# The last attention's VectorE order: a group's maximum right behind its bias, the neighbour's inversion and division after it

### What is the reference?

```python
def _L3_xattn_ref(query, key, value, attention_mask, Wq, Wk, Wv, Wo):
    ...
    q = split_heads(query, Wq, Lq)
    k = split_heads(key, Wk, Lk)
    v = split_heads(value, Wv, Lk)
    scores = jnp.einsum('bhqd,bhkd->bhqk', q, k) / jnp.sqrt(jnp.float32(D_HEAD))
    scores = jnp.where(causal[None, None], NEG_INF, scores)
    scores = jnp.where(key_valid, scores, NEG_INF)
    attn = jax.nn.softmax(scores, axis=-1)
    ctx = jnp.einsum('bhqk,bhkd->bhqd', attn, v)
    ...
    return ctx @ Wo.T
```

### What was edited?

In the last attention (n == 3) VectorE's program for one group is reordered. Before: bias, inversion of the neighbouring group, maximum, division of the neighbouring group. After: bias, maximum, inversion, division. The instructions, their operands and their waits are the same; a wait moves with its instruction.

```diff
                     if n == 3:
-                        if weights:
-                            invert(*before)
                         after(v, use)
                         v.tensor_reduce(mx[:, g, :], raw, AX_X, ALU.max, negate=True).then_inc(sem(f"max{n}"), 1)
                         if weights:
+                            invert(*before)
                             divide(*before)
                         return
```

### What did one profiled run look like?

One profiled execution on the slowest core, in us unless ns is written; L12 is line 12 of the kernel. 1 busy time (PEld: TensorE's weight loads), 2 busy tenths in 40 slices (PEclk: granted clock), 3 DMA queues, 4 the chain that ended last, 5 costly groups with the idle time before them and its releaser, 6 DMA issues.

```text
span 796.1 us, 14333 instructions
## 1 busy us (share of the span) xinstructions
PE 713.6 (90%) x4844; PEld 619.0 (78%) x4844; DVE 422.0 (53%) x1301; ACT 348.0 (44%) x876; POOL 162.8 (20%) x194
## 2 busy tenths in 40 slices
PE   5999999889799999769998889999867887799998
PEld 5899998669688888558986779999845554699997
DVE  4877777736766567854355631212457678211112
ACT  1344444530155555434420144443367786344432
POOL 6333333100200000221202131211032144212110
PEclk9999999989999999988996579999979898699999
DMA  7600000031000000001100000110000000001100
GB/s 250 178 1 2 1 0 1 0 106 34 14 1 1 2 0 0 1 1 27 40 8 14 0 1 27 53 41 26 1 0 1 1 13 2 0 27 53 49 18 27
DMA packets 22339, 20.38 MB, mean 26 GB/s; under 512 B 7572, under 2 KB 17045, under 8 KB 22293
## 3 DMA queue, kind: packets, MB, share of 16 engines
q1 hardware_dynamic: 20821, 17.69, 7.4%
q10 hardware_dynamic: 1472, 2.10, 0.9%
HBM read 19.25 MB, written 0.52 MB: 25 GB/s over the span
## 4 chain that ended last, share of the span: by engine, by line
PE 73%; DVE 14%; ACT 7%; issue 3%; POOL 1%; DMA 1%; SPq 0%; DVEq 0%; POOLq 0%; ACTq 0%
PE bank L1156 21%; PE bank L637 9%; PE bank L698 5%; PE bank L1136 5%; PE bank L648 5%; PE bank L1137 5%; PE bank L1138 5%; PE bank L692 4%; PE bank L684 3%; PE bank L628 3%; ACT pr L884 3%; DVE xn L457 2%; DVE pr L786 2%; DVE stats L435 2%; PE bank L578 1%
## 5 line engine op out<-in xcount | busy, mean ns | idle before, releaser
L1156 PEld LDWEIGHTS bank<-we,hT 128*128 128x128 f32 x1536 | 180.1, 193 | 4.5 <-DMA we<-in_L_experts 0.7
L1156 PE MATMUL bank<-we,hT 128*128 128x128 f32 x1536 | 180.5, 276 | 0.5 <-DMA we<-in_L_experts 0.5
L1325 DVE SCALAR_TENSOR_TENSOR x<-bank,r_cb,x 128x128 f32<-128x128 f32 x256 | 72.1, 344 | 204.6 <-PE bank L1156 204.4
L1227 ACT ACTIVATE hT<-bank,we 128x512 f32<-128x512 f32 x160 | 107.8, 688 | 133.6 <-PE bank L1138 133.5
L450 POOL TENSOR_TENSOR rstd<-ve,exponent 128x1 f32<-128x1 f32 (+1 forms) x56 | 34.6, 617 | 300.9 <-DVE ve L440 300.9
L897 ACT ACTIVATE pT<-bank 77x512 f32<-77x512 f32 x96 | 56.4, 588 | 62.6 <-PE bank L692 62.2
L692 PE MATMUL bank<-ident,pr 128*77 128x128 f32 x384 | 61.4, 285 | 13.7 <-DVE pr L786 13.6
L1136 PE MATMUL bank<-tokens_high,w_high 128*128 128x512 f32 x160 | 69.5, 434 | 1.6 <-issue 1.6
L692 PEld LDWEIGHTS bank<-ident,pr 128*77 128x77 f32 x384 | 47.0, 154 | 30.2 <-issue 20.6
L698 PE MATMUL bank<-pT,va 77*128 77x256 f32 x256 | 67.1, 384 | 0.7 <-ACT oT L903 0.6
L1137 PE MATMUL bank<-tokens_low,w_high 128*128 128x512 f32 x160 | 65.5, 410 | 0.0
(11 more groups left out here) (196 smaller groups left out, 1165.4 us busy)
## 6 DMA issues: line engine op xcount, KB each, us to landing
we<-in_L_experts SPq DMA_DIRECT2D x32, 256.0 KB, 2.7
we<-in_L_experts SPq DMA_DIRECT2D x24, 128.0 KB, 2.1
x<-in_x SPq DMA_DIRECT2D x2, 256.0 KB, 3.1
L0q<-in_L_xattn_Wq SPq DMA_DIRECT2D x1, 512.0 KB, 6.2
L0qs<-in_L_xattn_Wq_swapped SPq DMA_DIRECT2D x1, 512.0 KB, 6.9
L0k<-in_L_xattn_Wk SPq DMA_DIRECT2D x1, 512.0 KB, 7.2
L0ks<-in_L_xattn_Wk_swapped SPq DMA_DIRECT2D x1, 512.0 KB, 7.6
L0v<-in_L_xattn_Wv SPq DMA_DIRECT2D x1, 512.0 KB, 8.2
```

The costliest lines, as they stand in the source:

```text
L1156: last = nc.tensor.matmul(bank[:, t * D:(t + 1) * D], h[:, nb, t * S:(t + 1) * S], we[n][j][:, offset + nb * D:offset + (nb + 1) * D], sta ...
L1227: nc.scalar.activation(hT[q % 2][:, nb, :], bank[:, :], func, bias=we[n][j][:, at:at + 1])\
L1325: last = v.scalar_tensor_tensor(x[:, tile, :], bank[:, t * D:(t + 1) * D], s3["cb"][:, tile, bass.ds(2 * i + j, 1)], x[:, tile, :], ALU.mu ...
```

### How fast was the old version?

| | us |
|---|---|
| median of 3 runs | 800.23 (796.8 to 800.85) |
| the profiled execution's own time | 798.24 |
| its span | 796.1 |
| PE busy in the span | 713.6 (90%) |
| DVE busy | 422.0 (53%) |
| ACT busy | 348.0 (44%) |
| POOL busy | 162.8 (20%) |

### Did it help?

Run time stayed within half a per cent, up by 0.45%.

With the change the kernel takes 802.84 us (median of 20 runs, 796.59 to 805.68); before, beside it, 799.65 us (20 runs, 796.78 to 801.34). The ratio is 1.0045, with a 95% interval of 1.0029 to 1.0061: slower by about 3.6 us (3.2 us by the medians). The profiled execution took 805.27 us, its span is 803.1 us.

What follows compares the result with a forecast made beforehand. ScalarE and TensorE were taken to share the limit, joined once in a step by GpSimd. Shorter waits and an unchanged chain through the stretched division summed to 0 to 2 us gained, likeliest 1: 799.2 us, between 796.0 and 802.0.

Steps and rivals of the forecast that it cites:

- the half per cent held likeliest: Whole kernel: time within 0.5% of before, chance 0.70; faster by over 0.5% had 0.19, slower by over 0.5% 0.11.
- ScalarE hardly waits for the maximum: Last attention: ScalarE waits 0.4 us in 64 us, 3.5 us over the stage; at most about 2 us credited.
- The division starts 0.3 us earlier where the inversion had waited, 0.2 us later where it had not: VectorE's groups: 0.46 us maximum leaves the division's path after a waiting inversion; otherwise inversion and division directly follow each other.
- The stretched division ends 0.34 us behind GpSimd whenever it starts: Division meeting GpSimd's spread, once a step: end about 0.34 us behind GpSimd, so the chain through it keeps its length.
- The strongest way to a slower kernel: Some 16 groups where nothing waited: later division reaches the transposes, 0.2 us each, 803.5 us; slower by over 0.5%: 0.11.

### Why was the prediction wrong?

The kernel was predicted at 799.2 us, between 796 and 802, with no difference as the likeliest outcome; it takes 802.84 us, 0.45% slower. That is within the half per cent held likeliest, but above the range, and the other way than the 1 us of gain.

The main cause is that the reorder makes the division of a step's first tick (a step is one batch, in four ticks) start about 0.2 us later behind its bias, and there it races GpSimd's 2.26 us spread of the keys. In the profiled execution before, two of six first divisions came in time and kept 0.47 us; after, all six come 0.21 to 0.57 us behind the spread's start and take 2.03 to 2.39 us, and TensorE waits for divisions for 14.4 us in the last attention, for 10.4 before. A step that lost the race takes 1.2 to 1.4 us longer at the full clock (9.78 us became 10.97 us when the reorder was made in that tick alone, and no other step moved by more than 0.21 us). Two such steps make about 2.6 of the 3.71 us by which the last attention, up to the experts, is longer in the trace. With GpSimd's long operations left out, the two orders take 789.90 and 789.81 us, a difference known only to about 3 us from the runs, and TensorE waits for divisions for 3.2 and 3.3 us: no cost of the reorder by itself is seen.

Point by point:

- **ScalarE hardly waits for the maximum, so the gain is 0 to 2 us, likeliest 1.** Right about the wait, which went from 3.5 to 3.1 us, but the gain shows only where no division meets GpSimd. With GpSimd's long operations left out the new order saves 0.08 to 0.15 us in each of six steps, 0.8 us in all, and gives 0.27 us back in the seventh.
- **The division starts 0.3 us earlier where the inversion had waited, 0.2 us later where it had not.** Right in the second half: from the bias's end to the division it was 0.43 us (647.32 to 647.75) and became 0.63 us (627.51 to 628.14). The first half was sized too high: where the inversion had waited it was 0.7 or 0.9 us and became 0.6 us, so 0.1 to 0.3 us earlier.
- **The stretched division ends 0.34 us behind GpSimd whenever it starts, so the chain keeps its length.** This step failed. The sentence holds for a division that is already behind GpSimd, as with 598.65 behind 598.31. It was taken to hold for every step, from a mean of 872 ns (read as one division in four stretched in this way) and one pair of rows. Of the 24 divisions in that mean four took over 2 us because of the spread, and two took 1.06 and 1.56 us because of GpSimd's splitting of the expert weights. The individual durations of the first divisions would have shown two of six at 0.47 us, one 0.03 us ahead of the spread and one 0.02 us behind; a shift of 0.2 us was seven to ten times that margin. The chain became 1.2 to 1.4 us longer in each of these two steps.
- **The strongest way to a slower kernel, 803.5 us, by later transposes in all groups where nothing waited.** The figure came close by luck, not by this way: with GpSimd's long operations left out the first six steps are 0.08 to 0.15 us shorter each, not longer, and with the new order in groups 1 to 3 alone TensorE waits for divisions no longer than before (10.5 us, 10.4 before).

TensorE's clock adds to it in the profiled execution. From the first spread to the experts, it had 43.2 us at 1.2 GHz after, 36.0 before; the difference lies in the last group (16.0 for 8.9), which lasts 1.36 us longer, while steps 1 to 6 have 10.2 us in both. Beyond this execution a lower clock is not shown: the mean granted clock is 0.931 over the 20 runs of the change, and 0.932 and 0.931 over two other sets of 23 and 11 runs of before. In the rows of steps 1 to 6 a low stretch sets in after TensorE had stood idle for a stretched division, not after each (step 7 has 6.8 us of it with a division of 0.47 us): the windows of the kernel after (us; busy time and count of PE, PEld, DVE, ACT, POOL; granted clock; DMA) show the same 2.34 us of work in 4 us with and without a fall behind it.

```profile
627.00:631.00 4.00, 2.34 (x27) 1.31 (x25) 3.86 (x7) 2.64 (x13) 2.26 (x1) 1.00 0.00 0
631.00:635.00 4.00, 3.29 (x30) 1.92 (x22) 2.97 (x9) 4.00 (x21) 0.00 (x0) 1.00 0.00 0
638.00:642.00 4.00, 2.34 (x23) 1.25 (x24) 3.90 (x8) 2.71 (x12) 2.26 (x1) 1.00 0.00 0
642.00:646.00 4.00, 3.79 (x20) 2.29 (x19) 2.20 (x6) 3.54 (x20) 0.00 (x0) 0.55 0.00 0
646.00:650.00 4.00, 4.00 (x25) 3.17 (x25) 1.49 (x6) 2.39 (x11) 0.00 (x0) 0.59 0.00 0
```

In all traces a step among the first six with a stretched division takes 12.4 to 13.1 us with 6.8 us at the lower clock, 11.4 to 12.4 us with 3.4, and 10.2 to 11.0 us with none. In the kernels where the spread waits for the first division no step of 1 to 6 has any.

What stays open: with the new order in groups 1 to 3 alone, 0.22% (0.02 to 0.43%) was lost, as much as with the first group alone (0.19%, 0.03 to 0.35%), though the two first divisions came in time as before. TensorE waited for divisions no longer in its trace, and its last attention was only 0.56 us longer; its 12 runs show a lower granted clock (0.927, before 0.932), but why it is lower is not settled. With the spread waiting for the first division, 2.5 us between the two orders were also left. There the second division met the spread for longer (1.52 us for 1.07), TensorE waited 1.7 us longer for divisions, and the first six steps took 1.32 us more at the full clock; without GpSimd's long operations they took 0.8 us less. So at least these 1.32 us belong to the same contention; the rest is not settled. How many of the first divisions come in time in executions without a profile is not known, so that the share of the race in the 3.6 us is known from one execution of each kernel only.

### What carries over to other kernels?

When an instruction shares something exclusive with another engine, look at every pair of the two, not at a mean: which of them starts first, and by how much, decides whether a shift of 0.2 us is worth nothing or 1.3 us. A reorder that shortens one engine's waits can lose such a race elsewhere. Here the lever was not the order on VectorE but when GpSimd starts: making the spread wait for the division took 1.2% off the kernel (788.93 us, 797.92 before), while the order moves less than half a per cent.

### What did the runs show of the hardware that was not expected?

The two engines delay each other whichever comes first, at very different prices: a division that is behind the spread pays up to 2.0 us (2.49 for 0.47), a spread that is behind the division 0.30 to 0.36 us (2.56 to 2.62 for 2.26). A difference in the starts of the records does not say alone who wins: 0.02 us behind the spread the division still won, 0.11 us behind it lost. Not every VectorE operation is hit: the maximum (one SBUF input) that started at 653.88 us, in the middle of a splitting of GpSimd from 653.20 to 654.35, took 0.47 us, and all 32 maxima of that kernel lie at 473 to 475 ns.
